# Attention: where the maximum over the two halves of each row is taken

### What is the reference?

```python
att = jnp.einsum('nqd,nkd->nqk', qm, km)
att = jax.nn.softmax(att, axis=-1)          # needs the maximum of every row of 1024 keys
...
att_out = jnp.einsum('nqk,nkd->nqd', att + batch_pos, vm)
```

### Which lines change?

The second-level maximum leaves VectorE. GpSimd takes it with eight one-column operations (maximum of the two halves, times -1) ahead of the split into parts, and waits for `max_done` itself. The first half of the split of the weights, with its waits for `wraw` and `wsplit`, now stands ahead of these eight operations; the `ka` loads and the second half of the weight split stay behind the parts.

```diff
@@ gpsimd, max_parts(n, i, p)
                 at_least(pool, mT_mm, n - 1)
-                pool.wait_ge(nmax_done, n + 1)
+                pool.wait_ge(max_done, CH * (n + 1))
+                at_least(pool, mp_steps, 4 * (n - 1))
+                pool.wait_ge(wraw_in[p], 16 * (i + 1))
+                at_least(pool, wsplit_out[p], 16 * i)
+                pool.tensor_tensor(wsplit[:, p, 0], wraw[:, p], nil[:, :], ALU.add).then_inc(w_split, 1)
+                for kt in range(KT):
+                    pool.tensor_scalar(nmax[:, b, kt:kt + 1], qmax[:, b, kt, 0:1], qmax[:, b, kt, 1:2], -1.0, ALU.max,
+                                       ALU.mult).then_inc(half_max, 1)
+                pool.wait_ge(half_max, KT * (n + 1))
                 pool.tensor_tensor(mparts[:, b, :, 0, :], nmax[:, b].rearrange("q (h t) -> q h t", h=2), zeros[:, :].rearrange("q (h t) -> q h t", h=2), ALU.add).then_inc(mp_steps, 1)
...
                     load_k(n + 2, (p + 2) % 4)
-                pool.wait_ge(wraw_in[p], 16 * (i + 1))
-                at_least(pool, wsplit_out[p], 16 * i)
-                pool.tensor_tensor(wsplit[:, p, 0], wraw[:, p], nil[:, :], ALU.add).then_inc(w_split, 1)
                 pool.wait_ge(w_split, 2 * n + 1)
@@ vector
             def tile_max(m, b, u):
                 dve.wait_ge(s_done, CH * m + u + 1)
+                if u == 0:
+                    at_least(dve, half_max, KT * (m - 1))
...
-            def head_max(m, b):
-
-                dve.wait_ge(max_done, CH * (m + 1))
-                at_least(dve, mp_steps, 4 * (m - 1))
-                dve.tensor_reduce(nmax[:, b % 2, :], qmax[:, b % 2], AX_X, ALU.max, negate=True
-                                  ).then_inc(nmax_done, 1)
```

More of the change, by code:

```diff
@@ L575, in attention_stage @@
         max_done = sc.sem("max_done")
-        nmax_done = sc.sem("nmax_done")
+        half_max = sc.sem("half_max")
         mp_steps = sc.sem("mp_steps")
@@ L786, in _ @@
                     tile_max(m, m, u)
-                head_max(m, m)
             def step(n, i, p):
@@ L794, in step @@
                         tile_max(n + 2, p + 2, u)
-                if ahead:
-                    head_max(n + 2, p + 2)
             rounds(dve, HEADS, 4, step)
```

### What does the profiler show before the change?

One profiled execution on the slowest core, in us unless ns is written; L12 is line 12 of the kernel. 1 busy time (PEld: TensorE's weight loads), 2 busy tenths in 40 slices (PEclk: granted clock), 3 DMA queues, 4 the chain that ended last, 5 costly groups with the idle time before them and its releaser, 6 DMA issues. The chain is left out here.

```text
span 1843.8 us, 35993 instructions
## 1 busy us (share of the span) xinstructions
PE 1440.3 (78%) x9830; PEld 792.2 (43%) x9830; DVE 1332.6 (72%) x2920; ACT 1022.7 (55%) x1952; POOL 691.2 (37%) x1118
## 2 busy tenths in 40 slices
PE   6497899999999999999657745999915452599991
PEld 2297133333333333333235534777712232477771
DVE  6501899999999999999223445977755878597774
ACT  3200488888888888888623343566634232256661
POOL 2401344444444444444001344056620044605663
PEclk8699699999999999999866666999957565699996
DMA  6973354455544555545442103177620000317764
GB/s 127 180 186 97 79 127 117 117 117 123 119 118 115 114 118 123 118 115 119 106 112 59 58 28 123 33 224 225 181 91 6 1 24 24 106 51 214 222 198 147
DMA packets 338475, 210.34 MB, mean 114 GB/s; under 512 B 124927, under 2 KB 294532, under 8 KB 338340
## 3 DMA queue, kind: packets, MB, share of 16 engines
q1 hardware_dynamic: 289616, 170.48, 36.3%
q0 software_dynamic: 34560, 31.84, 6.4%
q10 hardware_dynamic: 14212, 7.01, 1.3%
HBM read 129.97 MB, written 82.39 MB: 115 GB/s over the span
## 5 line engine op out<-in xcount | busy, mean ns | idle before, releaser
L774 DVE TENSOR_REDUCE at_qmax<-at_ps_s 128x1 f32<-128x512 f32 x1024 | 631.6, 682 | 57.7 <-PE at_ps_s L806 55.8
L747 ACT ACTIVATE at_probs<-at_ps_st 128x512 f32<-128x512 f32 x1024 | 572.9, 602 | 113.5 <-PE at_ps_st L821 101.3
L806 PE MATMUL at_ps_s<-at_ka,at_qa 56*128 56x512 bf16 x1024 | 344.8, 393 | 20.8 <-DMA at_ka<-s_k 16.3
L821 PE MATMUL at_ps_st<-at_qa,at_ka 59*128 59x512 bf16 x1024 | 338.6, 385 | 18.9 <-DMA at_qa<-at_mT 8.9
L827 PE MATMUL at_ps_o<-at_probs,at_va 128*9 128x256 f32 x4096 | 318.4, 383 | 17.6 <-ACT at_oT L758 9.2
L1456 POOL DMA_INDIRECT s_ys<-f_yt,f_slot_id x184 | 188.0, 1022 | 231.8 <-ACT f_yt L1477 188.5
L1486 ACT ACTIVATE f_h<-f_psH,f_bias 128x512 f32<-128x512 f32 x248 | 170.5, 688 | 167.3 <-PE f_psH L1633 163.1
L1109 POOL DMA_INDIRECT s_xs<-kp_f,kp_pos x104 | 116.9, 1124 | 278.9 <-DVE kp_pos L1098 163.7
L1583 DVE TENSOR_TENSOR f_hl<-f_h,f_hh 128x512 fp32r<-128x512 f32 x248 | 173.9, 701 | 8.5
L821 PEld LDWEIGHTS at_ps_st<-at_qa,at_ka 59*128 59x128 bf16 x1024 | 78.8, 93 | 227.2 <-issue 120.7
L688 POOL DMA_DIRECT2D at_ka<-s_k x256 | 146.3, 573 | 50.3 <-PE at_ps_st L821 29.5
(11 more groups left out here) (282 smaller groups left out, 2282.0 us busy)
## 6 DMA issues: line engine op xcount, KB each, us to landing
f_wt<-s_wsp SPq DMA_DIRECT2D x92, 512.0 KB, 4.3
s_xs<-at_blank SPq DMA_DIRECT2D x130, 262.0 KB, 4.8
at_qa<-s_q SPq DMA_DIRECT2D x128, 96.0 KB
at_ka<-s_k POOLq DMA_DIRECT2D x256, 48.0 KB, 3.2
f_xt<-s_xs SPq DMA_DIRECT2D x46, 262.0 KB, 3.9
s_wsp<-at_wsplit SPq DMA_DIRECT2D x64, 144.0 KB, 2.3
rb_window<-s_table SPq DMA_DIRECT2D x16, 516.0 KB, 4.3
at_wraw<-in_Wraw SPq DMA_DIRECT2D x64, 72.0 KB, 2.1
```

The lines of the kernel that those rows point to most:

```text
L747: act.activation(probs[:, j // 2, ds(j % 2, 512)], ps_st[:, slot(p, j), :], ACT.Exp).then_inc(exp_done, 1)
L774: dve.tensor_reduce(qmax[:, b % 2, u // 2, u % 2:u % 2 + 1], ps_s[:, slot(b, u), :], AX_X, ALU.max).then_inc(max_done, 1)
L806: pe.matmul(ps_s[:, slot(b, u), :], qa[rows, b, ds(u // 2, P)], ka[rows, b, ds(u % 2, 512)], start=True, stop=True).then_inc(s_done, 1)
L821: pe.matmul(ps_st[:, slot(b, j), :], ka[rows, b, ds(j // 2, P)], qa[rows, b, ds(j % 2, 512)], start=True, stop=True).then_inc(st_done, 1)
```

### How fast was the old version?

| what | value |
|---|---|
| time, median of 3 runs | 1850.79 us (1846.52 to 1851.61) |
| the profiled execution | 1845.53 us, span 1843.8 us |
| busy in the span | PE 1440.3 us, DVE 1332.6, ACT 1022.7, POOL 691.2 |
| busy from 440 to 540 us (inside the attention) | PE 94.3 of 100 us, DVE 92.8, ACT 85.7, POOL 47.8 |
| L774, the 1024 tile maxima on DVE | 631.6 us busy, 682 ns each; 57.7 us idle before them, 55.8 of it until `ps_s` came from PE |
| L781, the 64 second-level maxima on DVE | 170 ns each, the first at 198.7 us, the last at 887.7 us |

### What happened to the run time?

The kernel now needs 8.9% more time.

| | before | changed |
|---|---|---|
| time, median | 1851.20 us (1846.52 to 1852.56) | 2014.55 us (2011.5 to 2016.49) |
| span of the profiled execution | 1843.8 us | 2014.8 us |
| from the first to the last second-level maximum, a head | 10.94 us | 13.54 us (by L706, 198.9 to 1051.9 us, 63 steps) |
| granted clock of TensorE, 300 to 800 us | 1.00 | 0.88 |

The ratio is 1.0886, with a 95% interval of 1.0861 to 1.0911: slower by 163 us. The 2.60 us a head make 164 us over 63 steps, so the loss is in the attention. VectorE's and ScalarE's own work is nearly as long as it was (busy 1333.8 us against 1332.6, and 1029.8 against 1022.7).

What follows compares the result with a forecast made beforehand. TensorE and VectorE were taken to pace each other inside a head; the change closes a loop of 12.4 us against 10.94. Less some tenths, 1.3 us over 62 heads, about 80 us: 1851 + 80 = 1931 us, range 1885 to 1970.

Steps and rivals of the forecast that it cites:

- the loop: In attention, each head's weights are issued behind the copied maxima of the previous head: 12.4 us a head against 10.94.
- taking the maximum off VectorE gains near nothing: VectorE waits for TensorE at the head's boundary, so the 0.17 us removed is worth at most 11 us, probably near nothing.
- the weights land about 2 us after the maxima are ready: Ahead of GpSimd's split: maxima ready at 514.3 us, weights landing at 516.15, parts some 2 us late for the transpose.
- Eight small operations of 0.16 us each, 1.3 us in all: GpSimd's one-column maxima before the parts: at most 0.2 us each, taken as 0.16, adding 1.3 us to the loop.
- 12.4 us a head, with the durations of an undisturbed TensorE: Transpose to transpose: 2.29 copy, 4.55 (+0.3) issue, 2.1 landing, 0.5 split, 1.3 operations, 1.07 parts, 0.3 hops.
- Some tenths less because copy and DMA issues close up: Behind the transpose's stall, copy and issues close up, taking some tenths off 1.45 us more a head, leaving 1.3.
- the 12.25 us a head of the forecast: Forecast length of an attention head: the loop's 12.4 us less some tenths where copy and issues close up.
- The 1.3 us that were forecast over 10.94: Forecast extra time of each attention head, counted over 62 heads as about 80 us.
- The strongest way to the other side: Weights issued earlier and operations of 0.1 us or less: slack covers the chain, 1841 us; faster by over 0.3%: 0.04.

### Why the prediction had the loop right and its price at half

**Main cause.** The change made the attention a loop that is longer than a head: it put GpSimd's wait for a head's weights in front of that head's maxima. The weights are issued only behind the DMAs of the previous head's maxima, so each head's maxima wait for those of the head before it: copy, about 4.8 us of DMA issues, 2.1 us of landing, split, eight operations, parts, transpose. That takes about 12.9 us (12.86 a head, measured with TensorE kept busy so that its clock stayed up), where a head took 10.94. Issuing the same loads one head earlier, with nothing else changed, took the kernel from 2014.55 to 1890.77 us; moving only the weight split back behind the `ka` loads took it to 1872.88 us. The rest of the 13.54 us a head is the half clock behind the long waits, worth some 40 to 45 us: in 31 of 63 steps the weights came last, and in the other 32 the tiles, which that clock had made late.

**It takes both parts.** With the maximum back on VectorE and the weights left in front the kernel took 1860.13 us (13 us over the kernel before); with the loads a head earlier and the split and the eight operations left in front on GpSimd, 1890.77 (44 us over); with both undone 1849.44 (ratio 1.0004). The two prices alone make 57 us, together they cost 163. Alone, each only just exceeds the slack ahead of the transpose (waits of about 0.6 us in every other head, and of about 1 us in each); together they close a loop that is some 2 us longer than a head.

**That taking the maximum off VectorE gains near nothing.** It did not show as a gain in any run, but no run isolates it: every kernel with the maximum off VectorE also has the eight operations. With the weight split moved back out of their way that kernel is still 1.4% slower than before.

**That the weights land about 2 us after the maxima are ready, that the parts are late, and that this closes a loop.** Right. In the changed kernel's trace the maxima of a head were ready at 532.84 us, the weights at 534.78, the split began at 534.98 and TensorE waited 3.44 us for the parts. The next step already went another way than the prediction's sum, which lets this loop pace every head: there the weights were in time and the tiles late.

**Eight small operations of 0.16 us each, 1.3 us in all: the first mis-sized term.** They took 0.28 us each and 2.12 us for eight. The 0.20 us of an eight-column addition had been taken as an upper bound for a narrower operation, and it is not one. That is 0.8 us more a head. Over 63 steps it makes 52 us, where the forecast of 1931 us was 83 short. With five operations and the last three left out, 1.4 us in all, close to the assumed length, the kernel took 1955.33 us, 59 us less (56 by the ratios) and still 24 above the forecast: this term is the larger part, and does not explain the rest.

**12.4 us a head, with the durations of an undisturbed TensorE: the missing term.** The prediction made TensorE wait some 2 us ahead of every transpose and put what follows such a wait at nothing, without a reason. With the long waits, of about 3 us in every other head, its clock fell to 0.50 and the tiles came late: the last tile maximum ended 10.2 us after the transpose, where it was 7.2 with the clock at 1.00. With TensorE kept busy in those waits by matmuls that nobody reads the clock stayed at 1.00 and the kernel took 1969.44 us, 40 to 45 us less.

**Some tenths less because copy and DMA issues close up.** 0.15 us were taken off. Where the clock was full the copy came 1.95 us after the transpose instead of 2.29, so 0.34; the DMA issues did not close up (4.4 to 5.2 us from copy to weight load, 4.8 on average, as before the change).

The terms add up: the 12.25 us a head of the forecast, plus 0.82 for the operations, less 0.19 for the copy, is 12.88; the kernel with TensorE kept busy had 12.86 us from transpose to transpose. The 0.68 from there to the 13.54 measured are the fall of the clock. Over 63 steps that is 52 us for the operations, less 12 for the copy, plus 43 for the clock: the 83 us by which the forecast was short. The 1.3 us that were forecast over 10.94 were half of the 2.60 that came. The range of 1885 to 1970 us was set mostly by the length of the operations and had no room for a second term on the same side. It was also cut short against its own figures: 0.25 us an operation was said to make 13.1 us a head, which less the same 0.15 us is 1851 + 62 x 2.0, about 1976 us; and the operations took still a little more, 0.265 us from one start to the next.

**The strongest way to the other side,** that the slack covers the chain and VectorE's 0.17 us is gained, asked for weights that land before the maxima and operations of 0.1 us. Neither was so; and with the weights a head earlier the split and the eight operations of 0.28 us in front of the parts still cost 44 us.

### What carries over to other kernels?

When an instruction is moved forward on an in-order engine, its waits move with it. Ask for each when it is fulfilled, and by what: here a DMA that is issued behind the very work which now waits for it. A wait in front of a chain and a longer chain can each be nearly free and together close a loop, so cost them as one cycle and not as two lateness terms. If the sum leaves TensorE standing for microseconds, price the stretch behind the wait at the lower clock too, and look for a duration of the very form of operation that is added.

### What did the runs show of the hardware?

- On GpSimd the width hardly mattered at this size, the form did: a one-column `tensor_tensor` took 0.193 us, an eight-column one 0.202, and a one-column `tensor_scalar` with one operand from a column and two operations 0.28. The first is the one-column addition of the kernel whose weight split was moved back:

```profile
L706 POOL TENSOR_TENSOR at_spare<-at_nil 128x1 f32<-128x1 f32 x64 | 12.3, 193 | 185.9 <-DVE at_qmax L784 165.7
```

  The Trainium skill (GPSIMD Engine Reference, section 3.1) has every GpSimd instruction pass two dispatch steps in software before its elements; the nearly equal 0.193 and 0.202 us agree. VectorE took the same eight maxima in one operation of 0.17 us, against 2.12 us in eight.

- In a wait of TensorE of 3.44 us the granted clock fell to 0.50, the 1.2 GHz level, and it stayed there for about 6.8 us, some 5.7 of them after TensorE had resumed; the waits of about 1 us in the same kernel left it at 1.00. With five operations, waits of 2.2 to 2.8 us were followed by 0.50 as well. Part of the price of such a wait lies behind it: here 0.68 us a head, 13.54 against 12.86.
